# Causal attention in a fused three-block kernel: transposed scores three rounds behind the scores, output products in odd rounds, the next batch's preparation in even ones

## What was changed

LAG goes from four rounds to three. The pairs' output products ("pv", "o") move from even to odd rounds, the preparation of the next batch from odd to even rounds, where the transposed maxima already were. Inside a round the order of the first steps now depends on its parity. The count of rounds stays 36. The second part of the split of q and k for the batches 2 and 3 comes one round later. SyncE's order of DMAs is as it was.

```diff
-        PAIRS, LAG = 8 * BATCH, 4
+        PAIRS, LAG = 8 * BATCH, 3
 ...
-            work = [None, None, None]
+            work, b = [None, None, None], r // 8
             if r % 2 == 0:
                 if 1 <= r // 2 <= 4 * BATCH:
                     work[0] = ("max", r // 2 - 1)
-                if r >= LAG + 2:
-                    work[1:] = [("pv", (r - LAG - 2) // 2), ("o", (r - LAG - 2) // 2)]
-            else:
-                b = r // 8
-                if r == 1:
-                    work = [("centre", 1), ("variance", 1), None]
-                if r % 8 == (3 if b == 0 else 1) and b + 1 < BATCH:
-                    work = [("q", b + 1), ("k", b + 1), None]
-                if r % 8 == 5 and b >= 1:
-                    work = [("y", b - 1), ("project", b - 1), None]
-                if r % 8 == 7 and b + 1 < BATCH:
-                    work = [("v", b + 1), None, None]
-                    if b + 2 < BATCH:
-                        work[1:] = [("centre", b + 2), ("variance", b + 2)]
+                if r % 8 == 0 and 1 <= b and b + 1 < BATCH:
+                    work[1:] = [("centre", b + 1), ("variance", b + 1)]
+                if r % 8 == 2 and 1 <= b and b + 1 < BATCH:
+                    work[1:] = [("q", b + 1), ("k", b + 1)]
+                if r % 8 == 4 and 1 <= b < BATCH:
+                    work[1:] = [("y", b - 1), ("project", b - 1)]
+                if r % 8 == 6 and b + 1 < BATCH:
+                    work[1:] = [("v", b + 1), None]
+            elif r == 1:
+                work = [("centre", 1), ("variance", 1), None]
+            elif r == 3:
+                work = [("q", 1), ("k", 1), None]
+            elif (r - LAG - 2) // 2 < 4 * BATCH - 1:
+                work[1:] = [("pv", (r - LAG - 2) // 2), ("o", (r - LAG - 2) // 2)]
 ...
-        ROUNDS = PAIRS + LAG
-        ROUND = [("scores", 0), ("transposed", 0), ("scores", 1), ("slot", 0), ("scores", 2),
-                 ("transposed", 1), ("scores", 3), ("slot", 1), ("transposed", 2), ("scores", 4), ("slot", 2)]
+        ROUNDS = PAIRS + LAG + 1
+        ROUNDS_OF = [[("scores", 0), ("transposed", 0), ("slot", 0), ("scores", 1), ("scores", 2),
+                      ("transposed", 1), ("scores", 3), ("slot", 1), ("transposed", 2), ("scores", 4), ("slot", 2)],
+                     [("scores", 0), ("scores", 1), ("transposed", 0), ("slot", 0), ("scores", 2),
+                      ("transposed", 1), ("scores", 3), ("slot", 1), ("transposed", 2), ("scores", 4), ("slot", 2)]]
 ...
-                    if kind == "transposed" and r >= LAG:
+                    if kind == "transposed" and LAG <= r < PAIRS + LAG:
                         st_unit(r - LAG, i)
 ...
-                if r in (4, 10, 18):
+                if r in (4, 11, 19):
                     second_part(r // 8 + 1)
 ...
-            for r in range(LAG, ROUNDS - 1):
-                if r in (4, 10, 18):
+            for r in range(LAG, PAIRS + LAG - 1):
+                if r in (4, 11, 19):
                     first_rest(r // 8 + 1)
                 drop_later_keys(r - LAG)
-                if r in (4, 10, 18):
+                if r in (4, 11, 19):
                     second_rest(r // 8 + 1)
```

More of the change, by code:

```diff
@@ L1125, in _ @@
                     pe.wait_ge(y_ready, y_after(1, BATCH - 1))
-                for kind, i in ROUND:
+                for kind, i in ROUNDS_OF[r % 2]:
                     if kind == "scores" and r < PAIRS and 5 * r + i >= AHEAD:
```

## The program it belongs to

```python
qkv = x @ W_attn.T + b_attn                  # x: (4, 512, 128), after a layer norm
q, k, v = heads(q), heads(k), heads(v)       # (4, 16, 512, 8)
q, k = q * f, k * f                          # a factor by position and channel
att = softmax(where(causal, q @ k^T / sqrt(8), min))
y = (att @ v) reshaped to (4, 512, 128) @ W_proj.T + b_proj
x = x + y
```

## The kernel as it stood

| | us |
|---|---|
| median of 3 runs (lowest, highest) | 1051.83 (1051.56, 1053.73) |
| the profiled execution: time, span | 1052.23, 1049.7 |
| TensorE matmul busy | 943.6 (90%) |
| VectorE busy | 795.0 (76%) |
| ScalarE busy | 689.3 (66%) |
| GpSimd busy | 488.4 (47%) |

### One profiled run, no edit

The page is one execution under the profiler, slowest core; times in us unless marked ns, Lnnn a source line. Parts: engine busy times, 40 slices in busy tenths (PEclk is TensorE's granted clock), DMA queues, the critical chain, the costliest instruction groups (busy, mean ns, idle before and its releaser), DMA issues. The chain is left out here.

```text
span 1049.7 us, 23561 instructions
## 1 busy us (share of the span) xinstructions
PE 943.6 (90%) x8231; PEld 642.6 (61%) x8231; DVE 795.0 (76%) x1378; ACT 689.3 (66%) x1848; POOL 488.4 (47%) x485
## 2 busy tenths in 40 slices
PE   6679999999999998998988986799999999999986
PEld 3567667676766765444544434576767667676754
DVE  4798879787887875677776754897878879787864
ACT  3467777777778774346654554677777777777854
POOL 3456556384645533133332234464646556374610
PEclk8899999999999999979998998999999999999999
DMA  7101000010001003020303000000101000010011
GB/s 224 30 22 29 20 22 20 21 32 22 22 20 30 20 20 96 7 91 3 92 3 92 3 2 11 21 23 20 30 20 30 22 21 22 21 30 20 20 31 31
DMA packets 30203, 34.46 MB, mean 33 GB/s; under 512 B 5511, under 2 KB 21175, under 8 KB 30135
## 3 DMA queue, kind: packets, MB, share of 16 engines
q1 hardware_dynamic: 28663, 33.04, 12.0%
q10 hardware_dynamic: 1152, 0.52, 0.2%
q0 software_dynamic: 320, 0.01, 0.0%
HBM read 6.10 MB, written 1.05 MB: 7 GB/s over the span
## 5 line engine op out<-in xcount | busy, mean ns | idle before, releaser
L1210 ACT ACTIVATE arena<-PS,arena 128x128 f32<-128x128 f32 x512 | 182.0, 375 | 118.4 <-DVE arena L1577 118.4
L2011 POOL TENSOR_TENSOR arena<-arena,sinT 128x512 f32<-128x512 f32 x128 | 190.4, 1509 | 116.6 <-DVE arena L1532 116.5
L2030 POOL TENSOR_TENSOR arena<-arena 128x1024 f32<-128x1024 f32 x64 | 121.9, 1905 | 91.3 <-DVE arena L1585 91.3
L644 PE MATMUL PS<-arena 128*64 128x128 f32 x1024 | 128.7, 280 | 23.4 <-ACT arena L1191 21.8
L644 PEld LDWEIGHTS PS<-arena 128*64 128x64 f32 x1024 | 113.1, 139 | 54.5 <-ACT arena L1191 46.9
L2024 POOL TENSOR_TENSOR arena<-arena 128x256 f32<-128x256 f32 x64 | 71.0, 1109 | 135.4 <-DVE arena L1546 131.4
L646 PE MATMUL PS<-arena 128*64 128x128 f32 x1024 | 128.7, 280 | 0.0
L646 PEld LDWEIGHTS PS<-arena 128*64 128x64 f32 x1024 | 113.1, 139 | 0.0
L1577 DVE TENSOR_REDUCE arena<-PS 128x4 f32<-128x512 f32 x128 | 87.9, 687 | 32.7 <-PE PS L646 31.8
L1210 ACT ACTIVATION_READ_ACCUMULATOR arena<-PS,arena 128x1 f32 x512 | 109.2, 213 | 0.0
L600 PE MATMUL PS<-wqkv_s,h_in 128*128 128x512 f32 x192 | 92.8, 483 | 13.0 <-DVE h_in L1514 12.0
(11 more groups left out here) (203 smaller groups left out, 2141.3 us busy)
## 6 DMA issues: line engine op xcount, KB each, us to landing
arena<-arena SPq DMA_DIRECT2D x128, 128.0 KB, 2.3
arena<-nsq SPq DMA_DIRECT2D x72, 128.0 KB
arena<-in_L_ffn_wqkv_dram SPq DMA_DIRECT2D x2, 768.0 KB, 7.6
arena<-constants_dram SPq DMA_DIRECT2D x1, 768.0 KB, 7.6
arena<-arena SPq DMA_DIRECT2D x48, 4.0 KB, 1.8
out_dram<-arena SPq DMA_DIRECT2D x3, 256.0 KB, 2.3
w_s<-in_L_ffn_w_dram SPq DMA_DIRECT2D x1, 682.0 KB, 7.9
arena<-in_L_attn_x_dram ACTq DMA_DIRECT2D x8, 64.0 KB, 3.6
```

The lines of the kernel that those rows point to most:

```text
L644: mm(o[0:64].rearrange("p (a c) -> p a c", a=2), qz[:, h, 0:64], split, start=False, stop=h % 4 == 3)
L1210: last = A(p_s[:, k, h, :], sc_ps[:, h * 128:(h + 1) * 128], ACT.Exp, bias=nmax[:, k, h:h + 1], accum_out=den[:, k, h:h + 1])
L2011: last = P.tensor_tensor(rs[:, 512 * c:512 * c + 512].rearrange("p (h a d) -> p h a d", h=HEADS, a=2), swapped, sinT[:, L % 2, j, c, :].re ...
L2030: P.tensor_tensor(p_s[:, k, :, :], p_s[:, k, :, :], rden[:, k, :].rearrange("p (h o) -> p h o", o=1).broadcast_to((128, HEADS, 128)), ALU. ...
```

## Measured

Slower: a run takes 3.0% more time than it did.

The kernel after takes 1083.27 us (median of 4 runs, 1078.37 to 1083.90), the kernel before beside it 1051.69 us: a ratio of 1.0303 with a 95% interval of 1.0276 to 1.033, about 32 us slower. The work is the same: instructions 23541 against 23561, VectorE busy for 797.4 us against 795.0. TensorE's busy time rose from 943.6 to 956.4 us, at a mean granted clock of 0.959 against 0.971.

What follows compares the result with a forecast made beforehand. The prediction took TensorE to set the pace in the steady rounds. From 1051.8 us it took 3 for the tail, added 14 for stalls and 2 for low clock, and took 4 for evener rounds: about 1060 us, between 1049 and 1070.

Steps and rivals of the forecast that it cites:

- The direction: Whole kernel: slower with 0.78, within 0.2% with 0.08, faster with 0.14.
- the strongest mechanism: Batch boundaries: with the shorter lag, maxima queued behind the stack's 18 large transfers stall TensorE, 14 us in all.
- The term for the steady rounds: Steady rounds: TensorE sets the pace, so a more even mix of slots wins back idle time, 4 us at most.
- the price of the new order of steps: Ordinary rounds: the short path of the maxima costs perhaps the evener mix's gain; some 1 us given back in the sum.
- 14 us of stalls: Batch boundaries: new waits for the maxima, 5 to 6 us at each of two, 3 us at the first.
- 2 us of low clock: After the stalls: longer stalls may repeat the low granted clock seen behind round 24's stall, 2 us more.
- the shorter path of the maxima: Ordinary rounds: costs perhaps as much as the evener mix gives; some 1 us given back for it.
- The tail: End of the block: one round with transposed scores alone goes, 3 us off.
- The other side: Batch boundaries: maxima pass the stack's last transfers, stalls under 1 us; with tail and evener rounds 1046 us; faster had 0.14.

## Afterwards

### Why the prediction fell short

The prediction said slower, 1060 us between 1049 and 1070; the kernel took 1083.27. The direction and the strongest mechanism were right. The term for the steady rounds had the wrong sign, and of the price of the new order of steps the sum held 1 us at most.

**The main cause.** The shorter lag makes TensorE wait for the transfer of the maxima: three small DMAs that write the row maxima of the scores into the stacked queries. With that wait and the maxima's subtraction left out, and all else as in the changed kernel, the ratio to the kernel before was 1.0169 instead of 1.0303: 14 of the 32 us, known to some 5 us. Most of it lies where the queries and keys of the next batch are stacked by 18 large DMAs: with only the issue order changed, so that the maxima went ahead of the last six of the 18, the ratio fell to 1.0197, 11 us less. The prediction had put 14 us of stalls and 2 us of low clock here. The size came out right by luck, since its make-up was wrong. The maxima for round 15 let TensorE go on 22.6 us after the transpose of round 12, where 22 were predicted, but TensorE asked for them after 20.5 us instead of 16, since the rounds ahead had become slower. So the three waits were 1.9 to 2.3 us each instead of 5 to 6. The clock did the rest, as two odd rounds of the changed kernel show (round 15 behind the transfers, then an undisturbed one, round 11; TensorE's busy time is the first figure behind the length, the clock the third from the end):

```profile
528.73:540.20 11.47, 8.72 (x59) 3.71 (x57) 4.01 (x8) 3.86 (x6) 1.50 (x4) 0.70 0.09 30
502.56:508.88 6.32, 5.86 (x58) 3.04 (x57) 3.88 (x8) 4.03 (x6) 2.74 (x3) 1.00 0.01 3
```

The round costs 5.2 us more, of which 2.2 are the wait for the transfer. The product with the values took 3.64 us in it instead of 2.36. Without the wait for the maxima, and all else the same, round 15 looks like an undisturbed one:

```profile
524.69:531.12 6.43, 5.86 (x60) 3.04 (x57) 3.96 (x8) 3.76 (x6) 1.50 (x4) 1.00 0.21 59
```

The three such rounds (7, 15 and 23) took 11.68, 11.47 and 12.22 us in the changed kernel and 6.42 to 6.43 us each without the wait: 16 us together. The Trainium skill says in "DMA: Bandwidth & Descriptors", section "Queues, rings and completion order", that each DMA engine takes descriptors in the order of its ring. The trace agrees: behind the stack the three small transfers took 2.5 to 3.2 us each, against a median of 1.7 us, and once they were issued ahead of the last six large ones the three waits of 1.9 to 2.3 us were gone.

**The step that failed: the steady rounds.** The prediction took TensorE as the limit of the rounds that repeat through the block, and concluded that other places for the slots (the product with the values, the transpose of its result, the preparation of the next batch) could only win idle time, 4 us at most. It set 1 us against that for the shorter path of the maxima. (Its terms add up to 1060.8, or 1061.8 with that 1 us; and its row of TensorE, busy for 9.16 of 10 us, leaves 0.9 us of idle time in a pair of rounds, not 0.3. Neither slip made the miss.) In place of a gain the runs showed a loss: without the wait for the maxima the rest of the change cost 1.69%, some 18 us, with the gain of the shorter tail already in it. Two things were wrong.

First, the places lose time. With the wait for the maxima gone and the old order of steps, what is left of the change still cost 0.94%, about 10 us, net of the tail. Before, the long product with the values stood in the same even round as VectorE's four operations on the maxima, and beneath it VectorE caught up (L924 is the product; L1847 and L1849 are the last two of the four, L1881 to L1887 reductions of scores; at the end VectorE waits for TensorE):

```profile
502.82 0.21 DVE L1847 CAST arena<-arena 16x128 bf16<-16x128 f32 x1
...
502.84 2.36 PE L924 MATMUL PS<-arena 128*32 128x512 f32 x32
503.07 0.28 DVE L1849 TENSOR_TENSOR arena<-arena 16x128 bf16<-16x128 f32 x1
503.28 0.67 DVE L1881 TENSOR_REDUCE arena<-PS 128x1 f32<-128x512 f32 x1
...
505.90 0.69 DVE L1887 TENSOR_REDUCE arena<-PS 128x2 f32<-128x512 f32 x1 [1.28 <-PE PS L954]
```

The change put that product into odd rounds and the preparation, which needs VectorE too, beside the maxima. The pair of rounds 28 and 29, with the same work, took 11.29 us instead of 10.13: in the even one VectorE was busy for 4.80 of 4.97 us and TensorE for 4.56, in the odd one TensorE for 5.85 of 6.32 and VectorE for 3.91. In rounds 12 and 13 it was 12.18 us instead of 10.13, but 0.9 us of that are a VectorE cast that a GpSimd operation held up (last section). The mix became evener for TensorE alone. A limit that holds over a pair of rounds is no limit of each round.

Second, the new order of steps has a price of its own. In even rounds the maxima's transpose now stands ahead of the second scores step, so VectorE's four operations come ahead of that step's reduction, and the fourth scores step waits for its bank. One even round of the changed kernel (DVE is VectorE; L1844 to L1851 the maxima, L1886 and L1887 the reduction):

```profile
497.51 0.27 DVE L1844 TENSOR_SCALAR arena<-PS 16x128 bf16<-16x128 f32 x1
...
498.38 0.28 DVE L1851 TENSOR_TENSOR arena<-arena 16x128 bf16<-16x128 f32 x1
...
498.59 0.54 DVE L1886 TENSOR_REDUCE arena<-PS 128x1 f32<-128x384 f32 x1
...
499.06 0.27 DVE L1887 TENSOR_REDUCE arena<-PS 128x1 f32<-128x128 f32 x1
...
499.38 0.39 PE L951 MATMUL PS<-arena 72*128 72x384 bf16 x2 [0.85 <-DVE arena L1887]
```

Waits of this kind come to 16.4 us in 19 places. In the kernel before, the same order of even rounds alone cost 1.21% (13 us). In the changed kernel without the wait for the maxima, the new order of even and odd rounds cost 0.75% (7 to 8 us). In the profiles some 6 us of that lie in rounds 12 and 20 alone (8.45 and 8.96 us instead of 5.86 each), where the cast of the maxima is held up by GpSimd. The order could not simply be put back: with the old order in even rounds the changed kernel took 1091.82 us, because the maxima came later, and the waits for them rose from 8.0 to 21.1 us. The order is a price of the shorter lag.

**The tail.** One round with transposed scores alone less was put at 3 us. From the last transpose of the maxima to the first product of the next block it was 23.6 us before and 18.9 after, 4.7 us less:

```profile
616.36 0.27 PE L914 MATMUL PS<-C,arena 128*16 128x128 f32 x1
...
639.98 0.61 PE L600 MATMUL PS<-wqkv_s,h_in 128*128 128x512 f32 x1 [4.13 <-DVE h_in L1514]
```

```profile
653.13 0.27 PE L916 MATMUL PS<-C,arena 128*16 128x128 f32 x1
...
672.02 0.77 PE L602 MATMUL PS<-wqkv_s,h_in 128*128 128x512 f32 x1 [4.74 <-DVE h_in L1516]
```

That term held, a little small.

**The other side.** The prediction's faster case needed the maxima to get through ahead of the stack's last transfers. The run with the changed issue order made that happen, and the kernel was still 1.97% slower than before. So that case was not a faster one either: places and order outweigh the tail.

Left open is the lag alone. With products and preparation in their old rounds it needs a fourth buffer of exponentials, where the kernel has three; no run shows it. How the low clock divides among the three parts isn't separated either: in rounds 25 and 27 the profile without the wait and with the old order has 8.79 and 9.00 us at clocks of 0.64 and 0.62, the one with the new order 6.08 us each at full clock.

### What to carry to other kernels

Before moving work between the steps of a pipeline, list for each step what both engines do in it: work of one engine that ran beneath a long operation of the other becomes visible when that operation moves away, even if the totals stay. A lag in rounds is a time allowance for the slowest path through it; count that path with the queue in which its transfer stands, and with the reordering that is needed to keep it short. A wait of 2 us on TensorE cost 5 here where the clock fell behind it.

### What the hardware showed unexpectedly

In rounds 12 and 20 of the changed kernel VectorE's cast of 16x128 elements took 1.76 us instead of 0.21, while GpSimd ran a long operation on two inputs in SBUF:

```profile
510.36 2.12 POOL L2106 TENSOR_TENSOR nsq<-rstd,nsq 128x1024 bf16<-128x1024 f32 x1
510.48 0.28 DVE L1846 SCALAR_TENSOR_TENSOR arena<-PS,arena 16x128 f32<-16x128 f32 x1
510.80 1.76 DVE L1849 CAST arena<-arena 16x128 bf16<-16x128 f32 x1
...
513.59 0.39 PE L951 MATMUL PS<-arena 72*128 72x384 bf16 x2 [2.39 <-DVE arena L1887]
```

The cast ended at 512.56, just behind GpSimd's end at 512.48; the operation with one input in PSUM, started during the same GpSimd operation, took its usual 0.28 us. TensorE's wait in that round grew from 0.85 to 2.39 us. The Trainium skill says in "SBUF — State Buffer", section "SBUF: two separate sides", that VectorE and GpSimd share one pair of ports under an exclusive lock, held for a whole instruction. The trace agrees with it: the cast ran until GpSimd had ended. The GpSimd operation belongs to the split of the next batch's queries and keys, part of which the change put one round later; before, it ended at 500.39, ahead of round 12's maxima, whose cast took 0.21 us at 502.82. With the old order of steps in even rounds the cast in these two rounds was held too, for 1.1 us, but rounds 12 and 20 took 5.86 us each; with the new order they took 8.53 and 8.17 us, as TensorE waits for the reduction behind the cast, and its mean granted clock fell to 0.80 and 0.89 there.
